# Further tiles of the neighbour lists made in 48 flat slots beside the node projection, and the sum of all nodes from the table

## The chip, the cores and the metric

The kernel runs on one core of a Trainium2 chip. Its engines work side by side and meet through semaphores: TensorE (PE, with its weight loads PEld), VectorE (DVE), ScalarE (ACT), GpSimd (POOL) and SyncE (SP), which here mostly issues DMAs. What counts is the device time of one execution in microseconds. The three runs shown took 1706.52 (the median), 1711.95 and 1705.8 us.

## The reference

Two graph layers over 4096 nodes with 512 features, each followed by a residual sum and a layernorm:

```python
# first: attention over listed relations, spread over the adjacency
attn = softmax(scores, axis=2)
x = _layernorm(x + (attn.sum(axis=0) / HEADS) @ x)
# second: 8 heads of graph attention over the same adjacency
Wh = einsum('nf,hfd->hnd', x, W)
e_src, e_dst = einsum('hnd,hd->hn', Wh, a1), einsum('hnd,hd->hn', Wh, a2)
e = leaky_relu(e_src[:, :, None] + e_dst[:, None, :], 0.2)
att = softmax(where(adj[None] > 0, e, NEG), axis=-1)
h = elu(einsum('hnm,hmd->hnd', att, Wh))
x = _layernorm(x + mlp(h))      # four dense layers, 512 -> 256 -> 128 -> 256 -> 512
```

The adjacency is sparse and uneven: nodes with low numbers have many neighbours. A row without any neighbour takes the mean over all nodes, which is why the sum of all rows of Wh is needed ("the lone row").

## The kernel before

The kernel is a row of stages. Each stage has its own semaphores and ends in a barrier of all engines (`stage`, L68); nothing of the next starts before the last engine or DMA of the stage is through.

1. `neighbour_sums`: A x for all nodes with fp16 pieces. Beside it the kernel lists, for each of 64 sections of 64 rows, which nodes have an edge into the section, in tiles of 128 nodes. A tile is made in three steps: ACT writes signs (`begin`), PE multiplies them with the section's step table (`choose`), DVE counts and adds a base (`count`), and the result is a column of `k.index`. Only the first FIX = 5 tiles of each section are made here.
2. `relation_scores`, `node_coefficients`, `relation_values`: the listed relations and, from them, two coefficients per node.
3. `project_nodes` (L1221, here the node stage): 32 tiles of 128 nodes. SP loads three parts of a tile; DVE mixes them (L1301, L1304), takes moments (L1307, L1309), POOL inverts the deviation (L1330, L1333), DVE normalises to x1 (L1315), PE transposes x1 (`turn`, L1346) and multiplies it with the weights (`project`, L1356, L1357), ACT copies the turned tile and the results out (L1378, L1382, L1384). POOL adds x1 to a running sum `x_sum` (L1337). PE's order in its loop is turn(2p+1), project(2p), turn(2p+2), project(2p+1); it does not leave this order. DVE and POOL go through the tiles one by one.
4. `attention_factors` (L1400, the fact stage): exponentials of the factors, the sum of all rows of Wh from `x_sum` (L1505, L1510), the lone row (L1450 to L1461), the rows scaled in 8 pieces of 4 tiles (L1467) and stored by SP (L1480). SP then stores the lone row and its words (L1483, L1484) and waits for them, not for the eight pieces.
5. `further_lists` (L1111, the list stage): the tiles past the fifth. ACT, PE and DVE each walk over 8 groups of 8 sections (`long_sections`, L1096), load each section's numbers into registers, branch, and make tile after tile (L1155, L1173, L1214, L1218). DVE also makes a table of the section of each tile, which SP stores and loads as one row (L1187 to L1206, L1139, L1141). SP waits here for the eight stores of stage 4.
6. `attend`: for each listed tile an indirect load of 128 rows of Wh, the weights, and a matmul into the section's sums. Then `finish_nodes`: elu, dense layers, layernorm.

The order of the work on each engine is the order of the code; there is no scheduler. What the change and the steps of the prediction touch is in stages 2 to 5.

## Time and profile before

| what | value |
|---|---|
| runs, median | 1706.52 us |
| the profiled execution, its time | 1713.45 us |
| its span in the trace | 1711.4 us |
| busy PE / DVE / ACT / POOL | 1161.2 / 1096.7 / 428.2 / 690.7 us |
| node stage (691.7 to 870.6) | 178.9 us, PE busy 158.7 |
| fact stage (870.6 to 914.6) | 44.0 us |
| list stage (914.6 to 1016.0) | 101.4 us, PE busy 8.9, DVE busy 21.7 |
| attention (1016 to 1490) | 474 us |

The trace is of one execution. Its times are counted from the start of the span; the execution's own time is 2.05 us more than the span. Busy times are those of instructions that compute or move data; waits, branches and register loads are not counted as busy. A row of the timeline gives start, duration, engine, line and operation, then what is written from what, and in brackets how long the engine was idle before and what ended that.

### The profile page before, as it was taken

The page shows a single profiled execution, that of the slowest core. Times are in us where ns is not written, and L with a number is a line of the kernel's source. Part 1 is how long each engine was busy: PE and PEld are TensorE (multiplying, and loading weights), DVE is VectorE, ACT ScalarE, POOL GpSimd, SP SyncE. Part 2 cuts the span into 40 slices and gives each one's busy share as a digit, 9 for nine tenths or more (in the row PEclk, how much of TensorE's full clock was granted, in tenths as well). Part 3 has the DMA queues.
Part 4 walks back from the last instruction along what each step waited for, and adds up shares of the span by engine and source line. Part 5 has one row for each costly group of instructions (what it writes and reads, how often), then busy time and mean ns, then how long its engine had stood idle before and what let it go on. Part 6 is the DMA issues. An engine that isn't in the chain of part 4 may idle for free. (4 is left out here: it accounts for less than half of the span.)

```text
span 1711.4 us, 35617 instructions
## 1 busy us (share of the span) xinstructions
PE 1161.2 (68%) x9393; PEld 685.6 (40%) x9394; DVE 1096.7 (64%) x2720; ACT 428.2 (25%) x781; POOL 690.7 (40%) x691
## 2 busy tenths in 40 slices
PE   2999999999998240599940006666666655568885
PEld 0444444444444110355520005555555544434342
DVE  8766665666666522577653109888888897655644
ACT  2534444444443300122211100001011111153320
POOL 2665536666100000344420017777777777300000
PEclk9999999999999565699985555565556665679997
DMA  9655544654550113565552017787788888412221
GB/s 349 223 162 154 181 149 144 189 160 125 190 176 11 52 37 32 174 207 198 196 185 83 0 65 243 229 249 248 236 257 253 262 264 261 127 50 94 80 97 74
DMA packets 146136, 276.44 MB, mean 162 GB/s; under 512 B 33627, under 2 KB 47232, under 8 KB 146093
## 3 DMA queue, kind: packets, MB, share of 16 engines
q1 hardware_dynamic: 107468, 160.77, 28.1%
q0 software_dynamic: 28720, 98.25, 19.4%
q10 hardware_dynamic: 9904, 16.92, 3.3%
q8 instruction: 19, 0.31, 0.1%
q14 instruction: 25, 0.20, 0.0%
HBM read 230.29 MB, written 45.60 MB: 161 GB/s over the span
## 5 line engine op out<-in xcount | busy, mean ns | idle before, releaser
L384 PE MATMUL sums_ps_agg<-xs,sums_adj 128*128 128x512 f16 x1024 | 387.3, 378 | 39.7 <-DVE xs L459 33.6
L1728 PE MATMUL att_ps_out<-att_rows,att_weights 128*64 128x65 f32 x4608 | 282.7, 305 | 190.4 <-DVE att_weights L1697 108.8
L385 PE MATMUL sums_ps_agg<-xs,sums_adj 128*128 128x512 f16 x1024 | 387.7, 379 | 0.0
L1636 POOL DMA_INDIRECT att_rows<-row_d,att_idx x288 | 321.7, 1117 | 113.4 <-issue 67.5
L1728 PEld LDWEIGHTS att_ps_out<-att_rows,att_weights 128*64 128x64 f32 x4608 | 247.7, 210 | 226.1 <-DVE att_weights L1697 158.4
L1688 DVE TENSOR_TENSOR att_higher<-att_t_bc,att_rows 128x512 f32<-128x512 f32 x288 | 198.3, 688 | 0.8 <-issue 0.3
L1697 DVE TENSOR_TENSOR att_weights<-att_higher,att_edges 128x512 f32<-128x512 f32 x288 | 194.4, 685 | 0.0
L387 PE MATMUL sums_ps_deg<-sums_one,sums_adj 128*128 128x1 f16 x1024 | 169.3, 165 | 0.0
L384 PEld LDWEIGHTS sums_ps_agg<-xs,sums_adj 128*128 128x128 f16 x1024 | 98.6, 96 | 165.7 <-issue 36.1
L299 ACT ACTIVATE sums_begun<-sums_slot_row,sums_leads 32x128 f16<-32x128 f32 x320 | 100.4, 388 | 210.9 <-PE sums_ps_row L366 165.5
L493 DVE TENSOR_SCALAR_CACHE_REDUCE sums_hit<-sums_ps_row,lists_slot 128x128 f16<-128x128 f32 x320 | 91.7, 345 | 89.5 <-PE sums_ps_row L366 72.5
L387 PEld LDWEIGHTS sums_ps_deg<-sums_one,sums_adj 128*128 128x128 f16 x1024 | 98.1, 96 | 123.0 <-issue 1.7
L1356 PE MATMUL node_ps_wh<-w,node_x_t 128*128 128x512 f32 x256 | 138.8, 633 | 0.0
L1654 ACT COPY out_all<-att_ps_out 128x260 f32 x64 | 24.0, 375 | 446.0 <-PE att_ps_out L1728 356.3
L615 POOL DMA_INDIRECT sums_eight_f<-in_adj_t_dram,sums_eight_i x80 | 120.1, 1501 | 38.1 <-issue 30.1
L312 ACT ACTIVATE sums_adj<-sums_adj_in 128x2048 f16<-128x2048 f32 x64 | 121.2, 1894 | 16.1 <-PE sums_ps_deg L387 10.8
L659 POOL DMA_INDIRECT list_d<-sums_eight_f,sums_eight_i x80 | 99.8, 1248 | 38.3 <-issue 30.4
L1684 DVE TENSOR_TENSOR att_edges<-att_rows,att_powers 128x64 uint16<-128x64 uint16 x288 | 64.0, 222 | 71.4 <-SPq L1619 59.9
L385 PEld LDWEIGHTS sums_ps_agg<-xs,sums_adj 128*128 128x128 f16 x1024 | 98.3, 96 | 0.0
L481 DVE SCALAR_TENSOR_TENSOR sums_two<-sums_adj 128x1024 f16<-128x1024 f16 x64 | 78.3, 1224 | 5.5
L1173 PE MATMUL list_ps_row<-lists_steps,list_begun 64*128 x33 | 8.9, 270 | 106.7 <-ACT list_begun L1155 41.6
L2038 POOL TENSOR_SCALAR fin_rstd<-fin_moments 128x4 f32<-128x4 f32 x8 | 1.9, 232 | 194.2 <-DVE fin_moments L1839 194.2
(321 smaller groups left out, 1459.0 us busy)
## 6 DMA issues: line engine op xcount, KB each, us to landing
sums_adj_in<-in_adj_t_dram SPq DMA_DIRECT2D x64, 1024.0 KB
att_t_bc<-trow_d ACTq DMA_DIRECT2D x64, 256.0 KB
row_d<-row_all SPq DMA_DIRECT2D x8, 1056.0 KB, 5.1
xs<-in_x_dram SPq DMA_DIRECT2D x8, 1024.0 KB, 12.6
rel_d<-sums_zeros SPq DMA_DIRECT2D x8, 1024.0 KB, 8.0
agg_d<-sums_agg SPq DMA_DIRECT2D x8, 1024.0 KB
node_parts<-agg_d SPq DMA_DIRECT2D x32, 256.0 KB
node_parts<-in_x_dram SPq DMA_DIRECT2D x32, 256.0 KB
```

The lines of the kernel that those rows point to most:

```text
L299: last = nc.scalar.activation(begun[0:NT, c % 2, q, :], slot_row[:, :], ACT.Sign, bias=leads[:, bass.ds(x, 1), q:q + 1].rearrange("t o q - ...
L312: nc.scalar.activation(adj16[:, c % R, :, :], adj_in[:, c % R, :, :], ACT.Copy).then_inc(cast_done, 1)
L384: nc.tensor.matmul(ps_agg[:, i, :], block_t, xs[:, j, 0:F], start=(j == 0), stop=False)
L385: nc.tensor.matmul(ps_agg[:, i, :], block_t, xs[:, j, F:2 * F], start=False, stop=(j == NT - 1))
L387: last = nc.tensor.matmul(ps_deg[:, i:i + 1], block_t, one16[:, :], start=(j == 0 and i == 0), stop=(j == NT - 1), skip_group_check=True)
L615: gp.indirect_dma_start(eight_f[:, e:e + 1], None, adj_flat, bass.IndirectOffsetOnAxis(ap=eight_i[:, e:e + 1], axis=0), bounds_check=N * N ...
L659: gp.indirect_dma_start(k.list_d, bass.IndirectOffsetOnAxis(ap=eight_i[:, e:e + 1], axis=0), eight_f[:, e:e + 1], None, bounds_check=LIST ...
L1356: nc.tensor.matmul(ps_wh[b][:, :], xt, k.w[:, f, :], start=(f == 0), stop=(f == KF - 1))
L1636: gp.indirect_dma_start(rows[:, i, :], None, k.row_d, bass.IndirectOffsetOnAxis(ap=idx[half][:, i - begin:i - begin + 1], axis=0), bounds_ ...
L1688: nc.vector.tensor_tensor(higher[:, i % 4, :, :], t_bc[:, bass.ds(dve.snap(s % TB, min_val=0, max_val=TB - 1), 1), :, :] .rearrange("p o h ...
L1697: nc.vector.tensor_tensor(weights[:, i, :, :], higher[:, i % 4, :, :], edges[:, i % 4, :].unsqueeze(1).broadcast_to([P, H, DS]), ALU.mult) ...
L1728: last = nc.tensor.matmul(ps_out[at:at + DH, (DH + 1) * p:(DH + 1) * (p + 1)], weights[:, i, h, :], rows[:, i, (DH + 1) * h:(DH + 1) * (h ...
```

## The change

- **The list stage is gone.** Its table of sections is made by DVE at the start of `relation_scores` and stored by SP at that stage's end; `node_coefficients` loads it.
- **Slots.** `node_coefficients` numbers the further tiles flat over all sections, and works out on DVE and PE, for each of XS = 48 slots, the section (`sec_x`), the column in the list (`pos_x`), and two offsets (`edge_x`, `lead_x`). Slots without a tile get a column behind the list.
- **The node stage makes three slots per pair of tiles.** ACT writes three signs (`begin`), POOL copies the three step tables of the slots' sections, for which it loads three section numbers into registers (`fetch_steps`), PE multiplies (`choose`), DVE counts in the even tile and adds the bases in the odd one (`count`, `add_bases`), POOL loads three column numbers and copies the columns to their places (`put_in_list`).
- **More than 48 further tiles** are all made by the old walk, which stands at the end of the fact stage inside a branch on `k.many`.
- **The sum of all nodes** is no longer kept by POOL. PE adds the rows of Wh themselves in the fact stage: 32 matmuls of a column of ones with the 512 values of a tile, in 8 pieces. DVE scales a piece once it is summed; the lone row comes after the sixth piece, and so do its stores. SP waits for all stores at the end of this stage.

The core of the diff (the arithmetic of the slots, the moved table and the moved walk are left out):

```diff
@@ project_nodes, DVE
+            def count(pair):
+                dve.wait_ge(counted, pair + 1)
+                dve.wait_ge(chosen, pair + 2)
+                dve.sem_inc(gate, 1)
+                for j in range(XT):
+                    at = (P + 1) * j
+                    last = nc.vector.tensor_scalar(hit[:, j, :], ps_row[:, at:at + P],
+                                                   k.edge_x[:, bass.ds(XT * pair + j, 1)], 0.0,
+                                                   ALU.is_le, ALU.add, accum_out=found[:, j:j + 1])
+                last.then_inc(hits, 1)
+            def add_bases(pair):
+                dve.wait_ge(hits, pair + 1)
+                dve.wait_ge(placed, pair + 1)
+                dve.sem_inc(gate, 1)
...
+                nc.vector.tensor_tensor(listed[:, :], found[:, :], bases, ALU.add).then_inc(counted, 1)
...
                     nc.vector.bn_aggr(moments[:, b, :], seen[:, b, :]).then_inc(moments_ready, 1)
+                    (count, add_bases)[b](pair)
                     dve.wait_ge(rstd_ready, t + 1)
                     dve.wait_ge(x1_st[b], 16 * (pair + 1))
                     dve.wait_ge(turned, t + 1)
-                    dve.wait_ge(x1_summed, t + 1)
                     nc.vector.tensor_scalar(x1[:, b, :], mixed[:, b, :], moments[:, b, 0:1], rstd[:, b:b + 1],
                                             ALU.subtract, ALU.mult).then_inc(x1_ready, 1)
@@ project_nodes, POOL
-                    nc.gpsimd.tensor_tensor(x_sum[:, :], x_sum[:, :], x1[:, b, :], ALU.add).then_inc(x1_summed, 1)
+            def fetch_steps(pair):
+                secs = [gp.value_load(k.sec_x[0:1, bass.ds(XT * pair + j, 1)], min_val=0, max_val=NS - 1)
+                        for j in range(XT)]
+                gp.wait_ge(chosen, pair + 1)
...
+            def put_in_list(pair):
+                at = [gp.value_load(k.pos_x[0:1, bass.ds(XT * pair + j, 1)], min_val=0, max_val=DUMP) for j in range(XT)]
+                gp.wait_ge(counted, pair + 2)
+                gp.sem_inc(gate, 1)
+                for j in range(XT):
+                    last = nc.gpsimd.tensor_copy(k.index[:, bass.ds(at[j], 1)], listed[:, j:j + 1])
+                last.then_inc(placed, 1)
+            fetch_steps(0)
+            with gp.Fori(0, NT // 2 - 1) as pair:
+                invert(2 * pair, 0)
+                fetch_steps(pair + 1)
+                invert(2 * pair + 1, 1)
+                put_in_list(pair)
@@ project_nodes, PE
+            def choose(pair):
+                pe.wait_ge(steps_ready, pair + 1)
+                pe.wait_ge(begun_ready, pair + 1)
+                pe.wait_ge(counted, pair + 1)
...
+            choose(0)
             turn(0, 0)
             with pe.Fori(0, NT // 2 - 1) as pair:
                 turn(2 * pair + 1, 1)
                 project(2 * pair, 0)
+                choose(pair + 1)
                 turn(2 * pair + 2, 0)
                 project(2 * pair + 1, 1)
@@ project_nodes, ACT
             with act.Fori(0, NT // 2 - 1) as pair:
                 keep_turned(2 * pair + 1, 1)
+                begin(pair + 1)
                 keep_projected(2 * pair, 0)
@@ attention_factors, PE
+            def add_rows(c):
+                for t in range(CH * c, CH * (c + 1)):
+                    rows = row_all[:, t, 0:GCOL].rearrange("p (h d) -> p h d", d=DH + 1)[:, :, 0:DH]
+                    last = nc.tensor.matmul(ps_sum[0:1, :], k.ones[:, 0:1], rows, start=(t == 0), stop=(t == NT - 1))
+                last.then_inc(summed, 1)
+            for c in range(3):
+                add_rows(c)
             pe.wait_ge(d_ready, 1)
             nc.tensor.matmul(ps_small[:, 0:1], d_all[:, :], k.ones[0:1, 0:1], start=True,
                              stop=True).then_inc(col_ready, 1)
+            for c in range(3, PIECES):
+                add_rows(c)
@@ attention_factors, DVE
+            def scale_rows(c):
+                dve.wait_ge(summed, c + 1)
...
+            for c in range(PIECES - 2):
+                scale_rows(c)
+            dve.wait_ge(summed, PIECES)
             lone = lone_row[:, 0:GCOL].rearrange("o (h d) -> o h d", d=DH + 1)
...
+            for c in range(PIECES - 2, PIECES):
+                scale_rows(c)
@@ attention_factors, SP
+            sp.wait_ge(k.rows_st, 16 * PIECES)
```

How the instructions stand on PE in the loop of the node stage, between the last product of an even tile and the first of the odd one. Before (`ps_turn` is what the transposes write, `ps_wh` and `ps_sd` what the products write, the digit is the buffer):

```order
L1356 MATMUL node_ps_wh0<-w,node_x1_t 128x512
L1357 MATMUL node_ps_sd0<-wa,node_x1_t 128x16
L1344 REGISTER_ALU
L1346 MATMUL node_ps_turn0<-ident,node_x1 128x128 x4
L1356 MATMUL node_ps_wh1<-w,node_x1_t 128x512
L1357 MATMUL node_ps_sd1<-wa,node_x1_t 128x16
```

The same place in the changed kernel (`ps_row` is what the picking matmuls write):

```order
L1393 MATMUL node_ps_wh0<-w,node_x1_t 128x512
L1394 MATMUL node_ps_sd0<-wa,node_x1_t 128x16
L1400 REGISTER_ALU
L1405 MATMUL node_ps_row<-node_steps,node_begun 128x129 x3
L1381 REGISTER_ALU
L1383 MATMUL node_ps_turn0<-ident,node_x1 128x128 x4
L1393 MATMUL node_ps_wh1<-w,node_x1_t 128x512
L1394 MATMUL node_ps_sd1<-wa,node_x1_t 128x16
```

Three picking matmuls have come in right ahead of the turn of the next even tile.

On DVE, the even tile from its moments to its normalisation (`node_x1`), before:

```order
L1307 BN_STATS node_seen<-node_mixed 128x6
L60 REGISTER_ALU
L1309 BN_AGGR node_moments<-node_seen 128x2
L1310 REGISTER_ALU
L1312 REGISTER_ALU
L1315 TENSOR_SCALAR node_x1<-node_mixed,node_moments,node_rstd 128x512
```

In the changed kernel, from the same moments on:

```order
L1320 BN_AGGR node_moments<-node_seen 128x2
L1290 REGISTER_ALU
L1294 ISA
L1294 TENSOR_SCALAR node_hit,node_found<-node_ps_row,edge_x 128x128
L1294 ISA
L1294 TENSOR_SCALAR node_hit,node_found<-node_ps_row,edge_x 128x128
L1294 ISA
L1294 TENSOR_SCALAR node_hit,node_found<-node_ps_row,edge_x 128x128
L1322 REGISTER_ALU
L1324 REGISTER_ALU
L1326 TENSOR_SCALAR node_x1<-node_mixed,node_moments,node_rstd 128x512
```

The counts, which read what the picking matmuls wrote, now stand between the moments and the normalisation that the next turn reads.

On PE in the fact stage, before (`fact_ps_sum` is the sum of all rows, `fact_ps_small` the largest factors as a column):

```order
L1500 MATMUL fact_ps_s<-ident,sd_all 128x128 x2
L1505 MATMUL fact_ps_x<-ones,x_sum 128x1 x4
L1510 MATMUL fact_ps_sum<-w,fact_x_col 1x512 x4
L1514 MATMUL fact_ps_small<-ones,fact_d_all 128x1
L1400 UNCONDITIONAL_BRANCH
```

And in the changed kernel:

```order
L1608 MATMUL fact_ps_s<-ident,sd_all 128x128 x2
L1617 MATMUL fact_ps_sum<-row_all,ones 1x512 x12
L1623 MATMUL fact_ps_small<-ones,fact_d_all 128x1
L1617 MATMUL fact_ps_sum<-row_all,ones 1x512 x20
L1494 TENSOR_LOAD many
```

The small matmul stands behind twelve of the thirty-two row sums.

## Rows read from the trace of the kernel before

Where a group is of the timeline, its columns are start, duration, engine, line, operation, and in brackets the idle time before.

**Rows 1.** Windows: stretch, busy us (instructions) of each engine, clock, DMA.

```profile
691.70:870.60 178.90, 158.72 (x640) 93.54 (x640) 116.15 (x160) 39.31 (x96) 80.66 (x98) 0.95 0.56 188
...
914.60:1016.00 101.40, 8.92 (x33) 3.33 (x33) 21.72 (x112) 11.97 (x33) 0.15 (x1) 0.50 0.00 0
```

**Rows 2.** Timeline, list stage and start of the attention: start, us, engine, line.

```profile
914.68 0.15 POOL L1134 IOTA list_tile_i<- 128x20 int32 x1 [21.35 <-POOLq L74]
...
996.93 0.15 DVE L1218 TENSOR_TENSOR index<-list_found,list_ps_row 128x1 f32 x1 [0.24 <-DVE list_hit L1214]
1016.03 1.30 SPq L1606 DMA_DIRECT2D b<-in_b_dram  x3
```

**Rows 3.** Timeline, one tile of the node stage.

```profile
793.01 0.55 DVE L1315 TENSOR_SCALAR node_x<-node_mixed,node_moments,node_rstd 128x512 f32<-128x512 f32 x1 [1.29 <-POOL node_rstd L1333]
...
793.47 0.74 DVE L1301 SCALAR_TENSOR_TENSOR node_mixed<-node_parts,c_all 128x512 f32<-128x512 f32 x1
...
793.61 0.66 PE L1346 MATMUL node_ps_turn<-ident,node_x 128*128 128x128 f32 x4 [0.40 <-DVE node_x L1315]
793.63 1.71 POOL L1337 TENSOR_TENSOR x_sum<-x_sum,node_x 128x512 f32<-128x512 f32 x1 [0.85 <-DVE node_x L1315]
...
794.34 1.55 DVE L1304 SCALAR_TENSOR_TENSOR node_mixed<-node_parts,cx_all,node_mixed 128x512 f32<-128x512 f32 x1
...
797.15 0.22 POOL L1330 TENSOR_SCALAR node_rstd<-node_moments 128x1 f32<-128x1 f32 x1 [1.81 <-DVE node_moments L1309]
...
798.06 0.55 DVE L1315 TENSOR_SCALAR node_x<-node_mixed,node_moments,node_rstd 128x512 f32<-128x512 f32 x1 [1.10 <-POOL node_rstd L1333]
```

**Rows 4.** Timeline, two early turns of the node stage.

```profile
713.03 0.63 PE L1346 MATMUL node_ps_turn<-ident,node_x 128*128 128x128 f32 x4
...
717.74 0.63 PE L1346 MATMUL node_ps_turn<-ident,node_x 128*128 128x128 f32 x4
```

**Rows 5.** Timeline, the last turn of the node stage.

```profile
860.70 0.66 PE L1346 MATMUL node_ps_turn<-ident,node_x 128*128 128x128 f32 x4 [0.16 <-DVE node_x L1315]
```

**Rows 6.** Timeline, PE, five picking matmuls of the first stage.

```profile
307.64 0.44 PE L366 MATMUL sums_ps_row<-lists_steps,sums_begun 64*128 x5
```

**Rows 7.** Timeline, end of the first stage and the scores' first DVE work.

```profile
586.02 0.70 PE L366 MATMUL sums_ps_row<-lists_steps,sums_begun 64*128 64x129 f16 x5 [2.15 <-DVE index L500]
586.75 0.35 DVE L493 TENSOR_SCALAR_CACHE_REDUCE sums_hit<-sums_ps_row,lists_slot 128x128 f16<-128x128 f32 x1 [0.88 <-PE sums_ps_row L366]
...
587.03 0.35 DVE L493 TENSOR_SCALAR_CACHE_REDUCE sums_hit<-sums_ps_row,lists_slot 128x128 f16<-128x128 f32 x1
...
603.21 0.15 DVE L677 TENSOR_SCALAR score_valid<-score_key_col 128x1 f32<-128x1 f32 x1 [10.15 <-DMA score_key_col<-list_d]
```

**Rows 8.** Timeline, DVE, after a register load in the first stage.

```profile
309.22 0.15 DVE L515 TENSOR_SCALAR lists_lead<-sums_ps_row 32x8 f32 x1 [1.17 <-issue]
```

**Rows 9.** Groups by line: count, busy us, mean ns, idle before.

```profile
L1629 POOL COPY att_idx<-index 128x8 int32 x36 | 16.1, 448 | 105.7 <-SPq L1610 105.6
```

**Rows 10.** Timeline, node coefficients.

```profile
648.78 0.19 DVE L944 TENSOR_TENSOR coef_others<-deg,coef_loop 128x32 f32<-128x32 f32 x1 [5.12 <-DMA coef_loop<-in_adj_diag_dram]
```

**Rows 11.** Timeline, fact stage.

```profile
872.87 3.59 PE L1510 MATMUL fact_ps_sum<-w,fact_x_col 128*1 128x512 f32 x8 [0.26 <-DVE fact_x_col L1436]
...
878.04 0.38 PE L1514 MATMUL fact_ps_small<-ones,fact_d_all 1*128 1x1 f32 x2 [1.57 <-DVE fact_d_all L1438]
...
880.57 21.51 DVE L1467 TENSOR_TENSOR row_all<-row_all,fact_v_fac 128x2048 f32<-128x2048 f32 x8
...
903.78 1.01 SPq L1484 DMA_DIRECT2D row_d<-fact_lone_words  x1
```

**Rows 12.** Waits of SP's queue, 868 to 1016: us, times, longest.

```profile
SPq L1400 <- DMA row_d<-fact_lone_words: 8.9, 1, 8.9
```

**Rows 13.** Windows, a stretch of the last stage.

```profile
1550.00:1600.00 50.00, 43.21 (x123) 20.20 (x124) 32.03 (x49) 22.40 (x25) 3.72 (x6) 1.00 0.29 104
```

**Rows 14.** Timeline, PE, last stage.

```profile
1559.50 1.09 PE L1894 MATMUL fin_ps_turn<-ident,fin_low 128*128 128x128 f32 x8 [1.77 <-DVE fin_low L1811]
```

More of the change, by code:

```diff
@@ L42 @@
 OFF = 16384.0
+XT = 3
+XS = XT * (NT // 2)
+DUMP = TAB + QT - 1
 M1, M2, M3 = 256, 128, 256
@@ L921, in _ @@
             sp.dma_start(loop[:, :], ins["adj_diag"]).then_inc(loop_ld, 16)
+            sp.dma_start(k.table[:, :], k.table_d).then_inc(table_ld, 16)
             sp.wait_ge(rows_ready, 1)
@@ L1385, in keep_projected, with begin @@
                                ps_sd[b][:, 0:2 * H].rearrange("p (two h) -> p two h", h=H)).then_inc(copied, 1)
+            def begin(pair):
+                act.wait_ge(chosen, pair + 1)
+                act.sem_inc(gate, 1)
+                for j in range(XT):
+                    last = nc.scalar.activation(begun[0:NT, j, :], slot_row[:, :], ACT.Sign,
+                                                bias=k.lead_x[:, bass.ds(XT * pair + j, 1)])
+                last.then_inc(begun_ready, 1)
+            act.wait_ge(slots_ready, 2)
+            begin(0)
             keep_turned(0, 0)
```

360 lines of the change are left out of this document (209 added, 151 removed).

## The prediction

> **What bounds the kernel now.** I read the windows by stage first, then the timeline where stages meet, then the chain inside the node stage. Two stretches matter. The list stage lasts 101.4 us, and in it the fullest engine (DVE) works 21.7 us and DMA nothing [rows 1]: it is 33 tiles made one after another behind register loads and branches. Its first work starts at 914.68, its last tile ends at 997.1, and the attention's first DMA issue is at 1016.03, 19 us later, while sequencers still walk sections that have no further tile [rows 2]. No engine's speed bounds it; the walk does. The node stage lasts 178.9 us with PE busy 158.7 at clock 0.95 [rows 1]. One tile there is a loop over three engines: DVE normalises (793.01), mixes the next tile, POOL inverts its variance (797.15), DVE normalises again (798.06), so 5.05 us [rows 3]. PE waits 0.40 us for that before its turn [rows 3]. An early turn that waited for nothing came 4.71 us after the one before [rows 4]; the turns of tiles 2 and 31 stand at 713.03 and 860.70, 29 tiles in 147.7 us, 5.09 us each [rows 4, 5]. So DVE with POOL binds by a little, PE is right behind, and anything put on PE's path there is paid in full.
>
> **The change part by part. The list stage goes.** From 914.68 to 1016.03 is 101.35 us [rows 2]. One change of stage stays (fact to attention in place of fact to list), so all of it is saved: -101.4. The data has 33 such tiles (33 picking matmuls, the PE count of the window [rows 1]) and there are 48 slots, so the old walk, kept for more than 48, is jumped over. Its test stands at the end of PE, DVE and ACT in the fact stage, beside SP's wait for the stores; I cost it at 0 (1 to 2 us if a jump over that much code delays the barrier).
>
> **The node stage: relief.** POOL's running sum of x1 goes. In the row it takes 1.71 us, and DVE's second mix beside it takes 1.55, while the first mix, same size and two inputs, takes 0.74 [rows 3]. Without the sum DVE's loop shrinks by 0.8 to 4.25 us per tile, and PE binds: 4.71 after a free turn, and 4.89 after one that waited (the turn after 793.61 comes at 798.06 + 0.55 + 0.05 = 798.66 [rows 3], less the 0.16 that such a turn waits [rows 5]). Mean 4.80 against 5.09: 29 x 0.29 = -8.4 us.
>
> **The node stage: the new wait.** This is the step that costs. On PE the order becomes project(2p), choose(p+1), turn(2p+2), project(2p+1). DVE's count of a pair stands ahead of the normalisation of the even tile, and it waits for choose. Turn(2p+2) needs that very x1. So between choose and turn PE has nothing: behind its waiting turn stands project(2p+1), whose input is ready, and it can't pass. Per pair: choose is three matmuls; five of this kind took 0.44 us at full clock [rows 6], so 0.35 with its issue. From the end of the five at 586.72 DVE's first count began at 586.75, and the next 0.28 later [rows 7]; I take 0.1 to 0.3 for the wait, since a gate and address instructions stand between wait and count, then 3 x 0.28 = 0.84, then the normalisation 0.55 and 0.05 to PE's turn (793.56 to 793.61 [rows 3]). That is 1.55 to 1.75 us of stall; I take 1.75. Choose and stall are 2.10 us, 15 times in the stage (the first pair is chosen before any x1 is needed): +31.5. Node stage in sum: 31.5 - 8.4 = +23.1; from 15 x 1.9 - 8.4 = +20 to, with an address cost of 0.3 on each count, +36. A pair then takes 2 x 4.80 + 2.10 = 11.7 us, where it was 10.2.
>
> **Does POOL keep up?** It now does, per pair, two inversions of about 0.9 (797.15 to 798.06 [rows 3]), six copies, and six register loads V. A POOL copy of 8 columns takes 0.448 [rows 9]; I give each of the six 0.45, though those of one column are likely shorter. That is 4.5 + 6V. It fits in 11.7 while V is at most 1.2. No row shows a register load on POOL. On DVE, one load, its address work and a wait already satisfied left 1.17 us idle [rows 8]: an upper end for one load there. The lower end is 0. I take 0.9, nearest to the DVE row less its wait, so 9.9 us per pair: hidden with 1.8 us to spare. Above 1.2 each further 0.1 costs 15 x 0.6 = 9 us.
> The Trainium skill has a price for this: "DMA: Bandwidth & Descriptors", section on latency and other measured facts, puts a tensor load at no less than about 600 ns. By that the POOL pair would be 8.1 us and hidden; no row here shows it on POOL.
>
> **Scores and coefficients.** The table's 13 small DVE operations move ahead of the scores, where DVE idles 10.15 us for the key column [rows 7]. The slot arithmetic in the coefficients (15 small operations in front, about 3 us at 0.2) stands in a 5.12 us wait for the diagonal [rows 10]; the 8 behind are some 1.7 us beside the store that ends the stage. Both 0; 2 us if the tail is not covered.
>
> **The fact stage.** Removed: 4 + 4 matmuls and a copy. Added: 32 row-sum matmuls of 512 columns. Four of that size took 3.59 us [rows 11], so 0.9 to 0.86 each, 27.5 us in all. Twelve stand ahead of the small matmul that gives d_col: it was at 878.04 [rows 11] and comes after 871.8 + 12 x 0.86 = 882.1. DVE's scaling began 2.53 us after it, at 880.57 [rows 11]; about 1 of that, the lone row's part, is moved behind, so it now begins near 883.7 (+3.1). Eight scalings take 21.5 us, 2.69 each [rows 11]; PE's last sum at 899.8 just meets DVE's sixth scaling, 899.8. Then the lone row (about 1.2 us) and two scalings end at 906.5, and the last store needs about 5 us: 911.5. Before, the end came not from the stores but from the lone words, issued until 904.8 and 8.9 us on the way [rows 11, 12]: 913.7. They now issue near 903.5, so land by 912.4. I take 912.2: -1.5 (from -3 to +5).
>
> **Sum.** -101.4 + 23.1 - 1.5 = -79.8 us. Profiled execution: 1713.45 (span 1711.4 and 2.05 around it), so 1633.7. The median of the runs shown, 1706.52, lies 6.9 below that execution; I subtract the same microseconds from it: 1626.7, said as 1627.
>
> **Rivals.**
> - *POOL becomes the bound.* If a register load on POOL costs 1.5 us, the pair is 13.5 us instead of 11.7: 15 x 1.8 = +27, 1654. For it: three loads stand in a row, each followed by address instructions, and the DVE idle of 1.17 [rows 8] is close to the limit of 1.2. Against: that idle holds more than the load. Chance 0.15.
> - *Copies block DVE.* Where POOL's operation runs beside a two-input mix, the mix doubles [rows 3]. If each of the six copies blocks a mix once for 0.45, DVE's pair is 2 x 4.25 + 0.84 + 0.2 + 2.7 = 12.2: 15 x 0.5 = +7.5, 1634. Against: three of them fall beside the counts, which read PSUM. Chance 0.08. The rule behind it is the Trainium skill's, "SBUF — State Buffer", section on who interferes with whom: a DVE operation with two SBUF inputs and a GpSimd operation that reads SBUF share a port pair that one of them holds alone. The 1.55 against 0.74 agrees.
> - *The stall is covered*, by the sequencers in some way that I don't see: 15 x 1.75 less, 1601. Against: PE keeps its order of matmuls. Chance 0.04.
> - *The other side: TensorE's clock falls.* If the new gaps of 1.75 us bring it from 2.4 to 1.2 GHz for the node stage, a pair is 19.2 + 0.7 + 1.75 = 21.6 us, +11.5 x 15 = +172, and the row sums double, +24: 1706.5 - 101.4 + 172 + 24 = 1801. It turns the change into a loss once the low clock holds for half of the stage. Against: the last stage has gaps of 1.77 us and PE busy 43 of 50, at a granted clock of 1.00 (2.4 GHz) [rows 13, 14]; the new node stage would be busy 9.95 of 11.7. Chance 0.03.
>
> **How the numbers follow.** The forecast has 0.70 (its own range 1615 to 1642, from the ends above), the rivals 0.30 together. The range of 8 in 10 reaches into the POOL case: 1612 to 1656. What a measurement of this kernel can tell from no change is about 0.5%, 8.5 us. Slower is the clock case, 0.03; within it 0.01, from a POOL load near 2 us; faster 0.96.
>
> **What would show it.** Right: no list rows; the attention's first issue near 937 in the span; a node stage near 202 us; in it every second turn of PE idle 1.5 to 1.8 us for DVE's x1, right behind three picking matmuls; the second mix at 0.75; clock 1.00. In the fact stage 32 sums without a gap, the small matmul after the twelfth. Wrong: PE's wait traced to POOL's steps or inversion, a pair over 12.5 us, the clock under 0.9 in the node stage, or a fact stage over 50 us.

## The result: 2.9% faster, where the forecast had 4.7%

The changed kernel takes 1658.99 us in the median of four runs (1651.13 to 1668.85), the kernel before 1708.95 (1705.8 to 1711.95). The ratio is 0.971, with a 95% interval of 0.965 to 0.977. The forecast was 1627 us with a range of 1612 to 1656: the direction is right, the time lies 3 us outside the range and 32 us above the forecast.

In the profiled executions the span fell from 1711.4 to 1656.6 us, by 54.8 where the sum said 79.8. By the medians the fall is 50.0 us: the profiled execution of the kernel before (1713.45) lies 4.5 us above its median, that of the changed kernel (1658.44) at its own. Stage by stage (each from the first work of the stage on the engine named):

| stretch | before | after | change | forecast |
|---|---|---|---|---|
| node stage: end of the coefficients to PE's first fact matmul | to 871.42 | to 910.79 | +39.4 | +23.1 |
| fact stage: from there to the next stage's first work | 43.3 | 46.2 | +2.9 | -1.5 |
| list stage | 101.35 | 0 | -101.35 | -101.4 |
| attention: first issue to last matmul's end | 474.75 | 466.6 | -8.2 | 0 |
| gap to the last stage's first matmul | 17.2 | 18.0 | +0.7 | 0 |
| last stage | 203.4 | 215.1 | +11.7 | 0 |

The windows of the changed kernel by stage (stretch, length, busy us and instructions of PE, PEld, DVE, ACT and POOL, granted clock, DMA share, GB/s) answer to [rows 1]:

```profile
691.90:910.60 218.70, 179.52 (x688) 104.18 (x688) 107.53 (x273) 52.23 (x144) 52.69 (x163) 0.87 0.46 154
910.60:957.00 46.40, 28.36 (x68) 5.70 (x68) 21.90 (x25) 1.42 (x3) 0.39 (x1) 0.84 0.79 236
957.00:1423.60 466.60, 276.99 (x4612) 241.72 (x4612) 400.14 (x865) 47.64 (x126) 337.59 (x324) 0.62 0.80 247
1423.60:1656.00 232.40, 166.91 (x448) 78.54 (x448) 114.56 (x160) 73.44 (x90) 10.30 (x17) 0.88 0.21 73
```

The list stage has no row any more, and its 33 tiles cost nothing of their own where they are hidden. But in the node stage PE's clock fell from 0.95 to 0.87, and PE is busy 179.5 us in place of 158.7 with 48 picking matmuls more. Those 48 take 0.35 us for three, so some 5.6 us; the rest of the growth, some 15 us, is the same matmuls, only slower.

The stall that was forecast is there. Timeline of the changed kernel around an even turn (start, duration, engine, line and operation, what is written from what, and in brackets the idle time before and what ended it):

```profile
712.85 0.35 PE L1405 MATMUL node_ps_row<-node_steps,node_begun 64*128 64x129 f16 x3
...
713.46 0.35 DVE L1294 TENSOR_SCALAR_CACHE_REDUCE node_hit<-node_ps_row,edge_x 128x128 f16<-128x128 f32 x1 [4.79 <-PE node_ps_row L1405]
...
714.28 0.54 DVE L1326 TENSOR_SCALAR node_x<-node_mixed,node_moments,node_rstd 128x512 f32<-128x512 f32 x1
...
714.88 0.66 PE L1383 MATMUL node_ps_turn<-ident,node_x 128*128 128x128 f32 x4 [1.68 <-DVE node_x L1326]
...
715.62 0.75 DVE L1315 SCALAR_TENSOR_TENSOR node_mixed<-node_parts,cx_all,node_mixed 128x512 f32<-128x512 f32 x1
```

Choose starts at 712.85 and the first of three counts at 713.46. The normalisation starts at 714.28, and PE's turn follows at 714.88, after 1.68 us without work. The second mix takes 0.75 us, where it took 1.55 [rows 3]. The turn after 714.88 of an even tile comes at 726.45, 11.57 us later; 11.7 was forecast. What was not forecast stands behind most of these stalls:

```profile
893.63 0.66 PE L1383 MATMUL node_ps_turn<-ident,node_x 128*128 128x128 f32 x4 [1.68 <-DVE node_x L1326]
894.12 1.62 PE L1393 MATMUL node_ps_wh<-w,node_x_t 128*128 128x512 f32 x2
...
895.82 2.06 PE L1393 MATMUL node_ps_wh<-w,node_x_t 128*128 128x512 f32 x2
...
897.89 1.10 PE L1393 MATMUL node_ps_wh<-w,node_x_t 128*128 128x512 f32 x2
```

And windows of the same kernel: a pair without such a stretch, a pair with one, and the stretch itself.

```profile
714.90:726.40 11.50, 9.86 (x43) 5.83 (x43) 6.61 (x18) 3.25 (x9) 3.25 (x10) 1.00 0.56 182
739.70:752.90 13.20, 11.56 (x43) 6.70 (x43) 6.64 (x18) 3.25 (x9) 3.27 (x10) 0.87 0.45 159
894.00:897.60 3.60, 3.60 (x9) 1.75 (x8) 2.33 (x6) 0.59 (x1) 0.79 (x2) 0.56 0.19 73
```

After the stall that ended at 893.63 two pairs of products of the projection take 1.62 and 2.06 us, then they take 1.10 again as always. The windows show the granted clock: 1.00 (2.4 GHz) in a pair of 11.5 us, 0.87 over a pair of 13.2 us, 0.56, so nearly the lower level of 1.2 GHz, in the stretch from 894.0 to 897.6. Of the 14 pairs between the second and the last even turn, 4 take 11.56 to 11.57 us and 10 take 13.24 to 13.26; with the tail behind the last even turn that makes 11 slow stretches of 1.69 us each, 18.6 us. Two later kernels with the same node stage (experiment 4, and the small iota of experiment 5) also show 11 slow stretches behind 15 stalls, though not behind the same ones.

### The profile page after: what moved, and what is told of

Read it like the earlier page. It is cut to its first block and busy times, and to the rows that moved or that the text cites. A ratio compares the mean times of both kernels' runs of the same rounds, so it can differ in the third digit from the quotient of the medians.

```text
span 1656.6 us, 35082 instructions
## 1 busy us (share of the span) xinstructions
PE 1194.7 (72%) x9467; PEld 694.7 (42%) x9468; DVE 1071.2 (65%) x2757; ACT 429.6 (26%) x796; POOL 654.6 (40%) x756
## 5 line engine op out<-in xcount | busy, mean ns | idle before, releaser
L387 PE MATMUL sums_ps_agg<-xs,sums_adj 128*128 128x512 f16 x1024 | 387.0, 378 | 40.1 <-DVE xs L462 33.9
L1874 PE MATMUL att_ps_out<-att_rows,att_weights 128*64 128x65 f32 x4608 | 275.9, 299 | 189.1 <-DVE att_weights L1843 98.5
L1874 PEld LDWEIGHTS att_ps_out<-att_rows,att_weights 128*64 128x64 f32 x4608 | 241.4, 206 | 224.2 <-DVE att_weights L1843 158.4
L1393 PE MATMUL node_ps_wh<-w,node_x_t 128*128 128x512 f32 x256 | 154.7, 696 | 0.0
L315 ACT ACTIVATE sums_adj<-sums_adj_in 128x2048 f16<-128x2048 f32 x64 | 121.3, 1895 | 15.4 <-PE sums_ps_deg L390 10.8
L1394 PEld LDWEIGHTS node_ps_sd<-wa,node_x_t 128*128 128x128 f32 x256 | 53.8, 210 | 71.5 <-issue 71.5
```

The source lines that it names most:

```text
L315: nc.scalar.activation(adj16[:, c % R, :, :], adj_in[:, c % R, :, :], ACT.Copy).then_inc(cast_done, 1)
L387: nc.tensor.matmul(ps_agg[:, i, :], block_t, xs[:, j, 0:F], start=(j == 0), stop=False)
L1393: nc.tensor.matmul(ps_wh[b][:, :], xt, k.w[:, f, :], start=(f == 0), stop=(f == KF - 1))
L1874: last = nc.tensor.matmul(ps_out[at:at + DH, (DH + 1) * p:(DH + 1) * (p + 1)], weights[:, i, h, :], rows[:, i, (DH + 1) * h:(DH + 1) * (h ...
```

## The experiments

Each was timed beside the kernel before on its own chip, and the ratios in brackets are to that kernel. It took 1701.5 to 1705.2 us there, against 1709 beside the changed kernel. So a difference of a few us to the changed kernel's 1659 can be one of chips, and the argument rests on the stage times, which come from each kernel's profiled execution. The theory was that the stall costs twice, once itself and once by the clock that falls behind it. The rivals were that the load of the stage brings the clock down whatever the gaps are, and that POOL or DVE had become the bound.

### 1. The stall taken away

```diff
-                    (count, add_bases)[b](pair)
+                    if b:
+                        add_bases(pair)
...
                                             ALU.subtract, ALU.mult).then_inc(x1_ready, 1)
+                    if not b:
+                        count(pair)
```

> In the node stage DVE makes the three counts of a pair behind the normalisation of the even tile, not ahead of it; all else is the changed kernel. In the changed kernel's trace a pair takes 11.56 us where TensorE keeps its clock and 13.24 us in the 11 of 15 pairs where the granted clock is halved for some 3.4 us after the 1.68 us stall. Theory (the stall costs twice: itself, and the clock behind it): the stall goes, a pair takes 2 x 4.80 + 0.35 = 9.95 us, the clock is 1.00, the node stage takes some 175 us in place of 218, and the time is 1659 - 43 = 1616 us. Rival (the clock falls by the load of the stage, whatever the gaps): only the stall goes, 15 x 1.7 = 25 us, slow stretches stay, 1634 us. Rival (PE waits for POOL's three copies of the steps or for DVE's later counts instead): a pair stays over 11 us, 1650 us or more.

Measured: 1626.79 us (0.955 of before, 0.952 to 0.957). Every pair takes 10.63 to 10.65 us, no slow stretch is left, the node stage ends at 879.0 in place of 910.8. That is 31.8 us earlier and not 43, because a pair is 10.64 and not 9.95: the count waits for choose in DVE's row still, and the odd turn is now late by 0.65 us. Timeline of this kernel:

```profile
793.76 0.66 PE L1386 MATMUL node_ps_turn<-ident,node_x 128*128 128x128 f32 x4 [0.65 <-DVE node_x L1327]
...
798.58 0.35 PE L1408 MATMUL node_ps_row<-node_steps,node_begun 64*128 64x129 f16 x3
...
798.85 0.66 PE L1386 MATMUL node_ps_turn<-ident,node_x 128*128 128x128 f32 x4
...
799.19 0.35 DVE L1294 TENSOR_SCALAR_CACHE_REDUCE node_hit<-node_ps_row,edge_x 128x128 f16<-128x128 f32 x1 [1.03 <-PE node_ps_row L1408]
```

The even turn (798.85) follows choose (798.58) without a wait; the odd one (793.76) waits 0.65 us for DVE. The window of the node stage in this kernel:

```profile
691.90:878.80 186.90, 162.04 (x688) 96.07 (x688) 108.65 (x273) 54.02 (x144) 53.16 (x163) 0.95 0.53 180
```

PE is busy 162.0 of 186.9 us here, a larger share than in the changed kernel (179.5 of 218.7), and keeps a clock of 0.95. The load theory falls.

### 2. The stall filled, wholly and in part

The first kernel makes three matmuls that nothing reads, the second one.

```diff
                 choose(pair + 1)
+                for _ in range(3):
+                    nc.tensor.matmul(ps_fill[:, :], k.ident[:, :], k.w[:, 0, :], start=True, stop=True,
+                                     skip_group_check=True)
                 turn(2 * pair + 2, 0)
```

> PE makes three further matmuls of 512 columns (its weights are the identity, the result is not used) between the picking matmuls and the turn, some 1.6 us, so that the stall is filled and the turn comes when it came. Theory (idle gaps of 1.68 us bring the clock down): no slow stretches, every pair 11.6 to 11.8 us, the node stage some 200 us, 1659 - 17 = 1642 us. Rival (the load brings it down): as many slow stretches as before or more, 1659 to 1665 us, and longer still if the added matmuls fall into them.

Measured: 1656.3 us (0.972, 0.968 to 0.975), no slow stretch, but every pair 12.43 to 12.44 us. The three matmuls took 2.84 us, not 1.6, as each is two passes. The clock theory held. The time said little, as the added work ate most of the gain: 15 x 0.87 = 13 of the 18 us. One matmul was the cleaner test. The three on PE's timeline (six rows of the trace, two for each):

```profile
800.96 2.84 PE L1418 MATMUL node_ps_fill<-w,ident 128*128 128x512 f32 x6
```

> One further matmul of 512 columns (two passes, 0.95 us) in the stall of 1.68 us, which leaves a gap of 0.73 us; three of them took 2.84 us and pushed the turn back, so that the gain was hidden. Theory (the long gap brings the clock down): every pair 11.57 us, no slow stretch, the node stage 18 us shorter than in the changed kernel, about 1640 us. Rival (a gap of any length or the load does it): slow stretches in many pairs, 1650 us or more.

Measured: 1637.46 us (0.960, 0.956 to 0.964). Every pair takes 11.57 or 11.58 us. PE's timeline in this kernel, from one choose to the turn behind it:

```profile
794.04 0.35 PE L1406 MATMUL node_ps_row<-node_steps,node_begun 64*128 64x129 f16 x3
794.31 1.13 PE L1418 MATMUL node_ps_fill<-w,ident 128*128 128x512 f32 x2
796.07 0.66 PE L1384 MATMUL node_ps_turn<-ident,node_x 128*128 128x128 f32 x4 [0.64 <-DVE node_x L1327]
```

The turn comes 2.03 us after choose as in the changed kernel (712.85 to 714.88 there), so nothing of the order of work is faster. Only the gap is 0.64 in place of 1.68 us. The node stage ends at 892.56 in place of 910.79: 18.2 us, what eleven slow stretches of 1.69 give. That is the second cost of the stall by itself. Work that nothing reads made the kernel some 18 us faster.

### 3. The relief alone

```diff
                                             ALU.pow).then_inc(rstd_ready, 1)
-                    gp.wait_ge(x1_ready, t + 1)
-                    gp.wait_ge(x1_summed, t + 2)
-                    nc.gpsimd.tensor_tensor(x_sum[:, :], x_sum[:, :], x1[:, b, :], ALU.add).then_inc(x1_summed, 1)
```

> The kernel before without POOL's running sum of x1 (the sum that the lone row takes is then zero, so that row is left out of the computation). It is the relief alone. The prediction: DVE's second mix takes 0.75 in place of 1.55 us, PE binds at 4.71 to 4.80 us per tile in place of 5.09, the node stage is 8.4 us shorter (170.5), and the time 1709 - 8.4 = 1700.5 us. Rival: the relief was oversized, since another wait takes its place: under 3 us. What the changed kernel's node stage took over the forecast would then be partly this.

Measured: 1693.35 us (0.993, 0.991 to 0.996). A pair takes 9.43 us in place of 10.34, and PE's first fact matmul comes at 859.30 in place of 871.42: 12.1 us, where the prediction had 8.4. Two more kernels of the old kind, from experiment 5, have that matmul at 870.10 and 870.65, which gives 10.8 and 11.4 us; the medians differ by 10.5. The timeline of this kernel on PE and DVE:

```profile
792.02 0.63 PE L1341 MATMUL node_ps_turn<-ident,node_x 128*128 128x128 f32 x4
...
794.19 0.75 DVE L1304 SCALAR_TENSOR_TENSOR node_mixed<-node_parts,cx_all,node_mixed 128x512 f32<-128x512 f32 x1
...
796.74 0.63 PE L1341 MATMUL node_ps_turn<-ident,node_x 128*128 128x128 f32 x4
```

The second mix takes 0.75 us, and the turns, 4.72 apart, wait for nothing. The prediction had charged every second turn with a wait. From the same kernel the price of the list work follows: with the clock kept a pair takes 11.57 - 9.43 = 2.14 us more (2.10 forecast), and the whole node stage 892.56 - 859.30 = 33.3 us (31.5 forecast).

### 4. The words of the lone row

In the fact stage the row sums took what was forecast and the scalings less (2.2 us a piece, not 2.69), yet the stage ended late. Its last issues, the windows around them and SP's wait at the end in the changed kernel:

```profile
921.52 0.38 PE L1623 MATMUL fact_ps_small<-ones,fact_d_all 1*128 1x1 f32 x2
...
922.75 13.29 DVE L1527 TENSOR_TENSOR row_all<-row_all,fact_v_fac 128x2048 f32<-128x2048 f32 x6
...
940.89 1.02 SPq L1586 DMA_DIRECT2D row_d<-fact_lone_words  x1
942.80 2.57 SPq L1579 DMA_DIRECT2D row_d<-row_all  x2
```

```profile
935.00:940.00 5.00, 4.16 (x10) 0.67 (x8) 1.80 (x5) 0.00 (x0) 0.00 (x0) 1.00 1.03 380
...
945.00:950.00 5.00, 0.00 (x0) 0.00 (x0) 0.00 (x0) 0.00 (x0) 0.00 (x0) 0.50 0.94 35
```

```profile
SPq L1591 <- DMA row_d<-row_all: 10.1, 1, 10.1
```

The small matmul is at 921.52, the scalings of six pieces follow, and the last store is issued by 945.37. Between 945 and 950 DMA moves 35 GB/s at a busy share of 0.94, where it moves 380 before. The store issued just ahead (940.89) is that of the words: 128 pieces of 4 bytes. SP waits 10.1 us for the last piece of rows.

```diff
@@ DVE, ahead of its wait for max_ready
+            for out, factor in zip(fold + [lone_words], (2.0, 4.0, 16.0, 256.0)):
...
+            last.then_inc(words_ready, 1)
@@ SP, ahead of its first store
+            sp.wait_ge(words_ready, 1)
+            sp.dma_start(k.row_d[N:N + 1, ROW:ROWD].rearrange("o (p c) -> (o p) c", p=P),
+                         lone_words[:, :].bitcast(i32)).then_inc(no_row_st, 16)
```

> In the fact stage the words of the lone row are folded by DVE while it waits for POOL's maximum, and stored by SP ahead of the first piece, not between the sixth and the seventh; the lone row itself (one run of 2 KB) stays where it is. In the changed kernel DMA moved only 35 GB/s at a busy share of 0.94 from 945 to 950 us, right after that store of 128 small pieces, and the last piece landed 10.1 us after its issue. Theory (the small pieces hold the queue): the hole goes, the attention starts 4 to 5 us earlier in its stage time (fact stage from 46.2 to about 41.5 us). Rival (the last pieces are late for the row sums, which end 28 us into the stage, whatever is stored between): no change, within 1 us.

Measured: the fact stage takes 42.3 us in place of 46.2, SP waits 6.9 us for the last piece in place of 10.1, and the stretch after the last pieces runs at 386 GB/s:

```profile
925.00:930.00 5.00, 5.00 (x13) 1.01 (x12) 5.00 (x3) 0.20 (x1) 0.00 (x0) 1.00 0.81 148
...
945.00:950.00 5.00, 0.00 (x0) 0.00 (x0) 1.33 (x1) 0.00 (x0) 0.00 (x0) 0.50 1.06 386
```

A hole stands now at 925 to 930 (148 GB/s), where the first pieces go out, and the stage ends earlier all the same. Not all of the 3.9 us is the place of the words in the queue: DVE makes them earlier too, and by that the last store is issued 33.9 us into the stage in place of 34.6. In the kernel's time the gain can't be seen (1658.2 us, 0.973, 0.971 to 0.976); in this trace the attention, which the edit does not touch, took 4.1 us more than in the changed kernel's. The stage time shows it.

### 5. The count inside POOL's inversion, and a late POOL

```diff
-                    (count, add_bases)[b](pair)
+                    if b:
+                        count(pair)
...
                                             ALU.subtract, ALU.mult).then_inc(x1_ready, 1)
+                    if b:
+                        add_bases(pair)
@@ PE, attention_factors
-            for c in range(3):
+            for c in range(2):
                 add_rows(c)
             pe.wait_ge(d_ready, 1)
```

The words go out early as in the last experiment.

> Three edits to the changed kernel. DVE counts in the odd tile, between its moments and its normalisation, where it waits 0.96 us for POOL's inversion anyway, and adds the bases behind that normalisation. The words of the lone row go out early, as in the run that did only this. The small matmul stands behind two pieces of row sums in place of three. Theory: the count (0.84 us) lies in a wait that is there, DVE's pair falls under PE's, a pair is 9.43 (the pair without any list work) + 0.35 = 9.8 us in place of 10.64 with the count behind the even normalisation; the fact stage falls from 42.3 to about 39 us. Time 1626.8 - 12.6 - 3.9 - 3.4 = 1607 us. Rival: POOL, which inverts, copies and loads registers in one row, now sets the pair: 10.6 us, and 1620 us.

Measured: 1610.02 us (0.943, 0.939 to 0.947). Every pair takes 9.81 or 9.82 us, so the list work now costs 0.38 us a pair, the picking matmuls and nothing else; POOL does not bind. DVE and PE around a count:

```profile
794.35 0.18 DVE L1320 BATCH_NORM_AGGREGATE node_moments<-node_seen 128x2 f32<-128x6 f32 x1 [0.15 <-DVE node_seen L1318]
...
794.94 0.35 DVE L1294 TENSOR_SCALAR_CACHE_REDUCE node_hit<-node_ps_row,edge_x 128x128 f16<-128x128 f32 x1 [0.41 <-PE node_ps_row L1408]
...
796.56 0.55 DVE L1327 TENSOR_SCALAR node_x<-node_mixed,node_moments,node_rstd 128x512 f32<-128x512 f32 x1 [0.72 <-POOL node_rstd L1346]
...
799.34 0.63 PE L1386 MATMUL node_ps_turn<-ident,node_x 128*128 128x128 f32 x4
```

The moments are at 794.35, the counts begin at 794.94 and the normalisation at 796.56; the turn of that tile, at 799.34, waits for nothing. The fact stage takes 41.5 us, not 39: DMA's busy share over the whole stage is 0.87, where the changed kernel had 0.79, so with the pieces earlier DMA has little left to give.

What was left over was in a stage that the change does not touch. The last stage took 212 to 215 us in every kernel with the slots so far, and 199.8 to 203.4 in the kernels of the old kind. The timeline of the changed kernel at the last stage's first moments:

```profile
1487.01 0.38 DVE L1985 BATCH_NORM_AGGREGATE fin_moments<-fin_seen 128x2 f32<-128x6 f32 x4 [0.15 <-DVE fin_seen L1980]
...
1494.79 0.25 POOL L2184 TENSOR_SCALAR fin_rstd<-fin_moments 128x4 f32<-128x4 f32 x1 [62.26 <-issue]
...
1500.47 1.75 PE L2040 MATMUL fin_ps_turn<-ident,fin_low 128*128 128x128 f32 x7 [8.96 <-DVE fin_low L1957]
```

```profile
1500.00:1550.00 50.00, 42.95 (x113) 20.80 (x114) 29.15 (x42) 18.35 (x22) 2.54 (x4) 0.91 0.26 88
```

The last fence is the window that follows. The moments are there at 1487.4. POOL, idle for 62 us, begins its inversion at 1494.79, 7.4 us later, with nothing that it waited for ("issue"). DVE and PE wait for it, PE 8.96 us. In the kernel before POOL began 0.2 us after the moments. Two ideas came to nothing. The first was the place of POOL's program, tried with 51 memsets in the kernel with the count in the odd tile and 76 in the kernel before.

```diff
+            for i in range(51):
+                nc.gpsimd.memset(spare[:, i:i + 1], 0.0)
```

> The same with 51 short memsets of POOL in the fact stage, where it is idle. It tests the late POOL of the last stage: in the changed kernel and its variants POOL's first inversion there began 7.2 us after the moments (in the kernel before 0.2 us), and that stage took 212 to 215 us in place of 203.4, though nothing in it was changed. Theory (it hangs on where POOL's program stands, which has 76 instructions more ahead of that point): with 51 more the 7.2 us are gone and the last stage takes 203 to 205 us, 8 to 10 us less than without them. Rival (it is what POOL did before, not where its program stands): no change, 7 us late again.

> The kernel before with 76 short memsets of POOL ahead of its iota in the fact stage, so that its program is as long ahead of the last stage as the changed kernel's. Theory (place of the program): POOL's first inversion of the last stage is 7 us late here too, and the last stage takes 212 to 215 us in place of 203.4: 1704 + 9 = 1713 us. Rival: nothing changes in the last stage, 1704 us (the memsets, some 5 us, are hidden, as POOL is idle until the row stores are through).

Measured: 1612.63 us (0.945, 0.941 to 0.949) with 51 memsets, POOL 7.0 us late as without them. The kernel before with 76 takes 1709.23 us (1.002, 1.000 to 1.004), POOL 0.2 us late, the last stage 199.8 us. The theory of the place falls. Then came the branches and the long code, the first two again as edits of the kernel with the count in the odd tile:

```diff
-            many = gp.value_load(k.many[0:1, 0:1], min_val=0, max_val=NS * (QMAX - FIX))
-            with gp.If(many > XS):
-                nc.gpsimd.iota(row_i[:, :], [[1, P * QT]], base=0, channel_multiplier=0).then_inc(iota_ready, 1)
+            nc.gpsimd.iota(row_i[:, :], [[1, P * QT]], base=0, channel_multiplier=0).then_inc(iota_ready, 1)
...
```

> The kernel with the count in the odd tile (three edits), and in the fact stage POOL fills the row of the old walk always, as the kernel before did, so that it neither loads the number of further tiles into a register nor branches there. In all seven kernels with the slots POOL's first inversion of the last stage came 7.0 to 7.4 us after the moments, in the three of the old kind 0.2 us. Where its program stands was ruled out by the memsets. Theory (the branch or the load in the fact stage leaves POOL in a state in which it resumes late): 0.2 us late, the last stage 203 to 205 us, about 1610 - 9 = 1601 us. Rival (it is the node stage's POOL work, or the long code that the other engines jump over): 7 us late as before, 1610 us.

> The same three edits, but the old walk for more than 48 further tiles is left out on PE, DVE and ACT (this data has 33), POOL's branch stays. Theory (the long code that these engines jump over is the cause, by their place in the program): POOL 0.2 us late, the last stage 203 to 205 us. Rival (it is POOL's own branch or loads): 7 us late. If neither this nor the kernel without POOL's branch changes it, the node stage's loads are left.

> The kernel before, where POOL loads one number into a register and jumps over one memset ahead of its iota in the fact stage. Theory (such a load or branch of POOL is the cause): 7 us late in the last stage, which takes 212 to 215 us in place of 203.4. Rival: 0.2 us late, nothing changed.

(The kernel without the walk leaves out further tiles past the 48th, which this data does not have.)

Measured: without POOL's branch 1596.79 us (0.938, 0.934 to 0.942), POOL 0.2 us late, the last stage 200.1 us. Without the old walk one run of 1608.2 us, POOL 7.4 us late. The kernel before with a load and a jump: one run of 1699.65 us, POOL 0.2 us late. So the long code is not the cause, and a branch or a load is not either, though taking the branch away cured it. What the cure brought back was the iota, and its own row tells the rest. POOL in the kernel without the branch, from the fact stage to its first inversion of the last stage:

```profile
871.80 0.39 POOL L1601 PARTITION_ALL_REDUCE fact_d_max<-fact_d_own  x1 [18.63 <-issue]
879.32 3.97 POOL L1604 IOTA fact_row_i<- 32x4608 int32 x1 [7.12 <-issue]
...
1435.75 0.26 POOL L2187 TENSOR_SCALAR fin_rstd<-fin_moments 128x4 f32<-128x4 f32 x1 [52.80 <-DVE fin_moments L1988]
```

The first inversion in the kernel without the walk:

```profile
1444.95 0.25 POOL L2182 TENSOR_SCALAR fin_rstd<-fin_moments 128x4 f32<-128x4 f32 x1 [62.27 <-issue]
```

And in the kernel with 51 memsets:

```profile
873.29 0.39 POOL L1602 PARTITION_ALL_REDUCE fact_d_max<-fact_d_own  x1 [18.82 <-issue]
873.55 1.51 POOL L1606 MEMSET fact_spare<- 1x1 f32 x51
...
1451.08 0.25 POOL L2192 TENSOR_SCALAR fin_rstd<-fin_moments 128x4 f32<-128x4 f32 x1 [59.55 <-issue]
```

Behind the reduction over partitions the iota stands 7.12 us idle; the memsets begin at once. The kernel before had the same 7.26 us ahead of its iota (877.73 to 885.00), hidden in the fact stage, where nobody waits for POOL. Where the iota is skipped, the 7 us come with the next operation of POOL that isn't a memset, a copy of 8 columns or an indirect DMA: here that is the first inversion of the last stage, and there everybody waits. The test:

```diff
+            nc.gpsimd.iota(spare[:, :], [[1, P]], base=0, channel_multiplier=0)
             many = gp.value_load(k.many[0:1, 0:1], min_val=0, max_val=NS * (QMAX - FIX))
```

> The changed kernel with one edit: POOL makes an iota of 32 x 128 right behind its reduction over partitions in the fact stage; nothing reads it. In every kernel so far whose POOL goes on with an iota there, that iota began 7.1 to 7.3 us after the reduction, while memsets behind the reduction began at once; the kernels that skip the iota had the 7.0 to 7.4 us ahead of their next tensor_scalar instead, which is the first inversion of the last stage. Theory (the first operation of that kind after the reduction pays 7.2 us, wherever it stands): the small iota begins 7.1 to 7.3 us after the reduction, hidden under the row sums; the first inversion of the last stage comes 0.2 us after the moments; that stage takes 200 to 205 us in place of 212 to 215, and the time is about 1659 - 10 = 1649 us. Rival (the long iota and copy, 8 us of work, matter, not the kind of operation): 7 us late in the last stage, 1659 us.

Measured: 1647.48 us (0.968, 0.965 to 0.970), the last stage 199.7 us in place of 215.1. The time alone would not carry this, as it lies 54.0 us under the kernel before on its chip where the changed kernel lies 50.0 under it; the stage time and the place of the inversion do.

```profile
917.66 0.39 POOL L1597 PARTITION_ALL_REDUCE fact_d_max<-fact_d_own  x1 [17.72 <-issue]
925.00 0.23 POOL L1600 IOTA fact_spare<- 32x128 int32 x1 [6.96 <-issue]
...
1488.35 0.38 DVE L1987 BATCH_NORM_AGGREGATE fin_moments<-fin_seen 128x2 f32<-128x6 f32 x4 [0.15 <-DVE fin_seen L1982]
...
1488.94 0.27 POOL L2186 TENSOR_SCALAR fin_rstd<-fin_moments 128x4 f32<-128x4 f32 x1 [52.61 <-DVE fin_moments L1987]
```

An iota of 0.23 us, 6.96 us behind the reduction, and the inversion is back to 0.2 us behind the moments. All fourteen kernels fit: 7.0 to 7.4 us late where no iota stands behind the reduction, 0.2 where one does. The Trainium skill has this kind of price: "GPSIMD Engine Reference", section on instruction dispatch, says that the first call to a freshly loaded kernel pays about 6 us for its code, with no instruction in the profile that shows it. The trace agrees in kind and shows 7.0 to 7.4 us here. That it is code that is loaded in these 7 us no row shows. No run leaves the reduction out either, but the kernels hold a second case. The first stage has a reduction too. From the kernel before:

```profile
28.03 0.38 POOL L603 PARTITION_ALL_REDUCE sums_all_max<-sums_own_max  x1 [26.51 <-DVE sums_own_max L445]
...
244.58 0.35 POOL L624 TENSOR_TENSOR sums_on_edge<-sums_on_edge,sums_apart 125x80 f32<-125x80 f32 x1 [8.57 <-issue]
```

Between these two rows POOL makes only copies and indirect DMAs. The first operation of another kind stands idle for 8.57 us, put down to "issue", and for 8.0 to 9.1 us in all fourteen kernels. In the kernel before nothing of this kind follows up to the node stage, where the first inversion comes 0.2 us behind its moments.

## Why the prediction was wrong, step by step

- **List stage, -101.4:** right; it is gone, and so is its end, the walk over empty sections. The jump over the old walk cost nothing that shows: the next stage begins within 1.5 us of SP's last wait.
- **The stall, 1.75 us, and choose, 0.35:** right in place, cause and size: 1.68 and 0.35. The rule behind it (PE does not leave its order, the count stands ahead of the x1 that it turns next) is what the first experiment undid, by moving the count.
- **The relief, -8.4:** right in kind, mis-sized: 12.1 us against this trace of the kernel before, 10.8 and 11.4 against the two other kernels of the old kind. PE makes a tile every 4.715 us once the sum is gone, not every 4.80, which gives 29 x 0.375 = 10.9.
- **TensorE's clock:** the step that failed. The sum put the clock behind the stall at nothing. It stood among the rivals with a chance of 0.03, as all or nothing: the whole stage at 1.2 GHz and 1801 us. It came in pieces, behind 11 of 15 stalls, 18 us in all. The evidence against it was one row of the last stage, a gap of 1.77 us in a stretch with a clock of 1.00 [rows 13, 14]. The row is right, and the changed kernel too has four pairs in which the gap of 1.68 us did nothing. One gap without a fall does not show that such gaps are free. The prediction's own sign of being wrong, a clock under 0.9 in the node stage, came with 0.87. A part of the stage at the low clock should have been a case of its own, between 1627 and 1650, and the range should have taken it in. By itself the clock would have brought the time to 1645, still inside the range; the terms below and the base did the rest.
- **POOL's pair:** right. Three register loads took 1.5 us together, the idle time ahead of POOL's copies below, so about 0.5 for one if they share it evenly, under both prices that the prediction worked with; the rival of POOL as the bound is dead. The rival of copies that block DVE had the wrong loser: both mixes take 0.75 us in the mean, and it is POOL's three copies that take 0.93 us beside a mix, against 0.42 behind the last mix. From the changed kernel:

```profile
885.52 0.93 POOL L1363 COPY index<-node_listed 128x1 int32 x3 [1.52 <-issue]
...
898.51 0.42 POOL L1363 COPY index<-node_listed 128x1 int32 x3 [1.26 <-issue]
```

- **Fact stage, -1.5:** measured +2.9. Row sums and their place as forecast (the last one 28 us in), the scalings faster. The missed step is the end: I let the words land with the rows' last piece, and put the last store at 5 us. Behind the words' 128 small pieces it took 10.1 us, and without them still 6.9. Putting the words first gives back 3.9 us of the stage.
- **Attention and last stage, 0:** attention took 8.2 us less, but this is no effect: over all the kernels it lies between 463 and 475 us, the kernel before at both ends (474.75 in its first trace, 463.5 with one load more). The last stage took 11.7 us more, and this is one: 7.4 us of late POOL, and then, as it seems, the clock, which is 0.91 from 1500 to 1550, behind PE's 8.96 us of waiting, where that stage had 1.00 [rows 13]. The iota that the change had dropped from POOL's path had paid it in a hidden place. The prediction counted the cost of what moved on POOL, not what its absence would leave for later.

In sum: the clock in the node stage +18.2 us; relief and list work together -1.9 (-12.1 + 33.3 = 21.2 against 23.1); the fact stage +4.4; what comes behind it +4.2. Together 24.9 of the 25.0 us by which the span missed the sum. The other 6.9 us of the 32 come from the base: the forecast took the sum from the median of the kernel before, 6.9 us under its profiled execution, and the changed kernel's profiled execution was at its median.

What stays open is why four of the stalls, of the same 1.68 us, leave the clock at 1.00, and what fills the 7 us of POOL. Its reduction in the fact stage is late as well, by 3.8 to 4.9 us behind the maximum that it reads in all fourteen kernels; that of the first stage, in the kernel before, by 0.1. No run took this apart.

The best kernel that the runs found is the one with the count in the odd tile, the words early and POOL's iota always made: 1596.79 us, 6.2% under the kernel before and 62 us under the changed one.

## What to carry to other kernels

Work that is put in an engine's spare time has to be put where nobody downstream waits: here the same three counts cost 2.1 us a pair ahead of the even normalisation, 1.2 behind it, and 0.4 in a wait that was there already. A short stall of TensorE can have to be paid twice, for itself and by the matmuls behind it, and a stretch of matmuls that nothing reads can be the cheaper stall. And when an operation disappears from a path where it cost nothing, ask whether it had paid a first-use cost for a later one.

## What the runs showed of the hardware

- **TensorE's granted clock fell behind a stall of 1.68 us in 11 of 15 cases**, in each of three traces, to 0.56 in the stretch looked at, and cost 1.69 us each time; with 15 gaps of 0.64 us in the same place, or 15 of 0.65 us at the odd turn, it never did.
- **GpSimd stood idle once after each reduction over partitions**, 6.9 to 7.4 us ahead of the first iota or tensor_scalar behind the one in the fact stage, 8.0 to 9.1 us ahead of the first tensor_tensor behind the one in the first stage, put down to "issue". Memsets, small copies and indirect DMAs don't pay it and don't clear it.
- **A DMA of 128 pieces of 4 bytes among stores of 1 MB** left 35 GB/s for some 5 us at a busy share of 0.94, where 380 GB/s moved at 1.03 just before.
